# A two-layer graph network: one-hots, edge attributes and the edge weight by other engines and from PSUM

### Which function is being tuned?

```python
# layer 0 (agg: W, b, eps); layer 1 (edge MLP: W1, b1, W2, b2)
msg = relu(x[src] + edge_attr_64)                      # edges x 64
agg = segment_sum(msg, dst)
x1  = layernorm(x + relu(((1 + eps) * x + agg) @ W.T + b))

m   = relu(concat([x1[src], x1[dst], edge_weight1], axis=1) @ W1 + b1) @ W2 + b2
out = layernorm(x1 + segment_sum(m, dst))
```

### Which lines change?

In both layers `window`, the node numbers that the comparison reads, lies in PSUM instead of SBUF. In layer 0 TensorE first brings the edge attributes to PSUM (a product with the identity), and VectorE adds them from there. In layer 1 the one-hots that spread `B` are no longer turned: a DMA writes the group's `dst` numbers to 96 partitions, and ScalarE makes `relu(1 - |dst - node|)` of them in two passes, with the node number of the partition as bias. The edge weights are a 97th row of these one-hots, and the weight's row of W1 a 97th row of the window of `B`, so that the same matmul spreads both and VectorE adds once. The host lays `dst` and the weights out in that order.

```diff
@@ -122,12 +124,11 @@
         gat = sb("gat", [P, RING, TILES * D])
         msg = sb("msg", [P, RING, TILES, D + 1])
         hot = sb("hot", [P, RING, TILES, WIN])
-        ew_t = sb("ew_t", [P, RING, TILES])
-        B_win = sb("B_win", [WIN, RING, D])
-        hotT = attr[0:WIN, 0:4, :].rearrange("p (w h) (j q) -> p w (h j) q", w=2, q=P)
-        edge_term = attr[:, 4:6, :].rearrange("p w (j d) -> p w j d", d=D)
+        B_win = sb("B_win", [WIN + 1, RING, D])
+        hotT = attr[0:WIN + 1, 0:4, :].rearrange("p (w h) (j q) -> p w (h j) q", w=2, q=P)
         dst_rows = hot.ap().rearrange("p u j q -> p (u j q)")[0:HALF, 0:2 * GROUP].rearrange(
...
@@ -150,9 +151,12 @@
         z_ps = [ps(f"z_ps{w}", 512) for w in range(2)]
         wide_ps = [ps(f"wide_ps{w}", 1024) for w in range(2)]
+        window = wide_ps[1][:, BATCH:BATCH + WIN]
         waits_carried = sem("waits_carried")
         weights_in = sem("weights_in")
+        edge_row_in = sem("edge_row_in")
         rows_in = sem("rows_in")
         dst_in = sem("dst_in")
         ident_made = sem("ident_made")
...
@@ -216,7 +220,14 @@
             return ea[bass.ds(edges(t, u), GROUP), :].rearrange("(p j) d -> p (j d)", p=P)
         def ew_v(t, u):
-            return ew[bass.ds(edges(t, u), GROUP), :].rearrange("(p j) o -> p (j o)", p=P)
+            return ew[0:1, bass.ds(edges(t, u), GROUP)]
+        def dst_row_v(t, u):
+            return dst_row[0:1, bass.ds(edges(t, u), GROUP)].to_broadcast([WIN, GROUP])
+        def dst_cols(u):
+            return hotT[0:WIN, u % 2].bitcast(I32)
         def batch_v(dram, s):
             return dram[bass.ds(s * BATCH, BATCH), :].rearrange("(p c) d -> p c d", p=P)
...
@@ -312,24 +323,30 @@
             with sp.Fori(0, n_pass) as k:
                 with sp.Fori(0, TURNS) as t:
                     own = turn_no(sp, k, t)
+                    m = turn_no(sp, k + n_pass, t)
                     for u in range(RING):
-                        sp.wait_ge(term_added[u], own)
+                        sp.wait_ge(added[u], m)
                         sp.dma_start(idx[:, u, :], src_v(t, u)).then_inc(idx_in[u], 16)
-                        sp.wait_ge(term_made[u], own)
-                        sp.dma_start(ew_t[:, u, :], ew_v(t, u)).then_inc(ew_in[u], 16)
                         start = window_start(sp, k, t, u)
                         sp.wait_ge(stored, ALL_STORED)
                         sp.wait_ge(B_spread[u], own)
-                        sp.dma_start(B_win[:, u, :], B_dram[bass.ds(start, WIN), :]).then_inc(B_in[u], 16)
+                        sp.dma_start(B_win[0:WIN, u, :], B_dram[bass.ds(start, WIN), :]).then_inc(B_in[u], 16)
+                        v, c = last_user(u, own)
+                        sp.wait_ge(B_spread[v], c)
+                        sp.dma_start(dst_cols(u).rearrange("p j q -> p (j q)"), dst_row_v(t, u)
+                                     ).then_inc(dst_spread[u], 16)
+                        sp.dma_start(hotT[WIN:WIN + 1, u % 2].rearrange("p j q -> p (j q)"), ew_v(t, u)
+                                     ).then_inc(ew_in[u], 16)
         @block.gpsimd
         def _(pool):
             pool.memset(ident[:], 0.0).then_inc(ident_made, 1)
             pool.iota(iota_i[:], pattern=[[1, WIN]], base=0, channel_multiplier=0).then_inc(ident_made, 1)
-            pool.wait_ge(ident_made, 2)
+            pool.iota(lane_i[:], pattern=[[0, 1]], base=0, channel_multiplier=1).then_inc(ident_made, 1)
+            pool.wait_ge(ident_made, 3)
             pool.affine_select(out=ident[:], in_=ident[:], compare_op=ALU.not_equal, fill=1.0, base=0,
                                pattern=[[-1, P]], channel_multiplier=1).then_inc(ident_made, 1)
...
@@ -386,7 +403,8 @@
             act.dma_start(W1AB[D:D + 1, D:2 * D], zeros[0:1, 0:D]).then_inc(weights_in, 16)
             act.dma_start(W2_65[0:D, :], W2).then_inc(weights_in, 16)
             act.dma_start(W2_65[D:D + 1, :], b2).then_inc(weights_in, 16)
-            act.dma_start(w_edge[:], W1[2 * D:2 * D + 1, :].to_broadcast([P, D])).then_inc(weights_in, 16)
+            for u in range(RING):
+                act.dma_start(B_win[WIN:WIN + 1, u, :], W1[2 * D:2 * D + 1, :]).then_inc(edge_row_in, 16)
             act.dma_start(B_dram[N_PAD:COLS, :], zeros[0:WIN, 0:D]).then_inc(stored, 16)
             act.dma_start(sum1.ap().rearrange("p (r c) -> p r c", c=ZERO_COLS),
                           zeros[0:D + 1, :].unsqueeze(1).to_broadcast([D + 1, COLS // ZERO_COLS, ZERO_COLS])
...
@@ -430,20 +448,25 @@
             each_turn(act, 0, n_pass, turn0, batch0)
-            def copy_turned(own, u):
-                act.wait_ge(hot_turned[u], own + 1)
-                v, c = last_user(u, own)
-                act.wait_ge(B_spread[v], c)
-                act.activation(hotT[:, u % 2], wide_ps[u % 2][0:WIN].rearrange("p (j q) -> p j q", q=P),
-                               ACT.Copy).then_inc(hotT_made[u], 1)
+            def make_hotT(t, own, u):
+                act.wait_ge(dst_spread[u], own * 16)
+                act.activation(hotT[0:WIN, u % 2], dst_cols(u), ACT.Abs, bias=node_behind[:, bass.ds(t * RING + u, 1)]
+                               ).then_inc(far_made[u], 1)
+                act.wait_ge(far_made[u], own)
+                act.activation(hotT[0:WIN, u % 2], hotT[0:WIN, u % 2], ACT.Relu, bias=ones[0:WIN, 0:1], scale=-1.0
+                               ).then_inc(hotT_made[u], 1)
             def turn1(k, t, m, own):
-                copy_turned(own, 0)
+                make_hotT(t, own, 0)
                 for u in range(RING):
                     if u + 1 < RING:
-                        copy_turned(own, u + 1)
+                        make_hotT(t, own, u + 1)
                     relu(m, u)
+            def window_on(k):
+                act.wait_ge(window_moved, n_pass + k + 2)
+                carry_wait(act)
             def batch1(s, c, m):
...
@@ -486,8 +509,18 @@
                 mm.then_inc(proj_done, 1)
+            def lift_attr(m, u):
+                pe.wait_ge(attr_in[u], m * 16)
+                v, c = last_user(u, m)
+                pe.wait_ge(added[v], c)
+                pe.matmul(z_ps[u % 2][:], ident[:], attr[:, u, :], start=True, stop=True).then_inc(attr_up[u], 1)
             def turn0(k, t, m, own):
+                lift_attr(m, 0)
                 for u in range(RING):
+                    if u + 1 < RING:
+                        lift_attr(m, u + 1)
                     segment_sums(m, u, D)
             def batch0(s, c, m):
...
@@ -515,19 +548,12 @@
             pe.wait_ge(windows_known, 1)
             n_pass = passes(pe)
             each_turn(pe, 0, n_pass, turn0, batch0)
-            def turn_hot(m, own, u):
-                pe.wait_ge(hot_made[u], m + 1)
-                v, c = last_user(u, own)
-                pe.wait_ge(hotT_made[v], c)
-                for j in range(TILES):
-                    mm = pe.transpose(wide_ps[u % 2][0:WIN, j * P:(j + 1) * P], hot[:, u, j, :], ident[:])
-                mm.then_inc(hot_turned[u], 1)
+            pe.wait_ge(edge_row_in, 16 * RING)
             def spread_B(m, own, u):
-                pe.wait_ge(hotT_made[u], own + 1)
+                pe.wait_ge(hotT_made[u], own)
+                pe.wait_ge(ew_in[u], own * 16)
                 pe.wait_ge(B_in[u], own * 16)
                 v, c = last_user(u, m)
...
@@ -538,10 +564,7 @@
                 mm.then_inc(B_spread[u], 1)
             def turn1(k, t, m, own):
-                turn_hot(m, own, 0)
                 for u in range(RING):
-                    if u + 1 < RING:
-                        turn_hot(m, own, u + 1)
                     spread_B(m, own, u)
                     if u >= 1:
                         segment_sums(m, u - 1, D + 1)
...
@@ -566,15 +589,15 @@
             dve.tensor_reduce(low_g[:], dst_rows, AX.X, ALU.min)
             dve.tensor_reduce(high_g[:], dst_rows, AX.X, ALU.max).then_inc(dve_setup, 1)
-            dve.wait_ge(ident_made, 3)
+            dve.wait_ge(ident_made, 4)
             dve.wait_ge(dve_setup, 2)
             for h in range(2):
                 dve.tensor_scalar(diag[:, h, :], ident[0:HALF, 0:HALF], low_g[:, h:h + 1], None, ALU.mult)
                 ins = dve.tensor_scalar(diag[:, 2 + h, :], ident[0:HALF, 0:HALF], high_g[:, h:h + 1], None,
                                         ALU.mult)
             ins.then_inc(dve_setup, 1)
-            dve.tensor_copy(window[:], iota_i[:])
             dve.tensor_scalar(batch_end[:], iota_i[:, 0:BATCHES], 1.0, float(BATCH), ALU.add, ALU.mult)
+            dve.tensor_copy(lane[:], lane_i[:])
             dve.memset(low_behind[:], float(N_PAD))
             dve.memset(final_i[:], 0)
             dve.memset(msg[:, :, :, D:D + 1], 1.0)
...
@@ -589,6 +612,7 @@
                 ins = dve.tensor_tensor(span[:, h * HALF:(h + 1) * HALF], z_ps[h][:, 0:HALF],
                                         low_all[:, h * HALF:(h + 1) * HALF], ALU.subtract)
```

(68 more changed lines are left out.)

### Where does the old version spend its time?

How to read it: one execution, slowest core, us unless ns; L and a number is a source line. 1 busy time by engine, 2 the same in 40 slices (tenths; PEclk the granted TensorE clock), 3 DMA queues, 4 the chain that set the end, 5 groups by cost and what they waited for, 6 DMA issues and landing times.

```text
span 4164.8 us, 43057 instructions
## 1 busy us (share of the span) xinstructions
PE 2018.6 (48%) x11769; PEld 1877.6 (45%) x11770; DVE 1139.8 (27%) x2293; ACT 579.4 (14%) x729; POOL 3151.5 (76%) x3133
## 2 busy tenths in 40 slices
PE   1323233333323332333466665766666666566666
PEld 1323233223323332333365665765656666565565
DVE  2212122222212221222233333333333233333333
ACT  0101011011101110111111111211111121111111
POOL 6777777777777777777577777777777777777776
PEclk9555555555655555565556665566666666666565
DMA  8222222222222222222111111111111111111111
GB/s 140 60 51 60 51 60 60 53 58 60 60 54 59 60 60 51 60 60 60 30 29 32 28 32 30 30 32 32 28 32 32 28 32 32 32 28 32 31 32 26
DMA packets 275090, 188.97 MB, mean 45 GB/s; under 512 B 186961, under 2 KB 197713, under 8 KB 275077
## 3 DMA queue, kind: packets, MB, share of 16 engines
q0 software_dynamic: 100032, 102.63, 13.1%
q1 hardware_dynamic: 134848, 58.67, 5.8%
q10 hardware_dynamic: 40197, 27.53, 2.7%
HBM read 169.17 MB, written 12.87 MB: 44 GB/s over the span
## 4 chain that ended last, share of the span: by engine, by line
POOL 73%; issue 23%; ACTq 1%; DMA 1%; POOLq 1%; PE 0%; DVE 0%; DVEq 0%; ACT 0%
POOL gat L343 73%; ACTq L380 1%; DMA sum<-zeros 1%; POOLq L253 0%; PE z_ps L485 0%; PE sum_ps L478 0%; POOLq L349 0%; PE wide_ps L507 0%; DMA gat<-in_x,idx 0%; DVE x_b L664 0%; DMA gat<-A_dram,idx 0%; DMA B_dram<-AB_b 0%; DVE stats L651 0%; ACT msg L399 0%; DVE hT L685 0%
## 5 line engine op out<-in xcount | busy, mean ns | idle before, releaser
L343 POOL DMA_INDIRECT gat<-A_dram,idx x1563 | 1605.2, 1027 | 505.4 <-issue 505.4
L343 POOL DMA_INDIRECT gat<-in_x,idx x1563 | 1545.3, 989 | 486.6 <-issue 475.7
L478 PE MATMUL sum_ps<-hot,msg 128*64 128x96 f32 (+1 forms) x6272 | 989.1, 344 | 1424.5 <-ACT msg L399 1424.0
L478 PEld LDWEIGHTS sum_ps<-hot,msg 128*64 128x64 f32 (+1 forms) x6272 | 905.5, 211 | 1479.6 <-ACT msg L399 1256.2
L536 PE MATMUL z_ps<-B_win,attr 96*128 96x64 f32 x3136 | 579.8, 365 | 28.3 <-ACT attr L438 28.3
L536 PEld LDWEIGHTS z_ps<-B_win,attr 96*128 96x128 f32 x3136 | 575.1, 283 | 39.8 <-issue 38.8
L399 ACT ACTIVATE msg<-gat 128x512 f32<-128x512 f32 x392 | 245.4, 629 | 2280.7 <-DVE gat L674 1337.1
L526 PE MATMUL wide_ps<-ident,hot 128*96 128x128 f32 x1568 | 330.0, 386 | 440.9 <-DVE hot L622 440.9
L526 PEld LDWEIGHTS wide_ps<-ident,hot 128*96 128x96 f32 x1568 | 258.3, 179 | 488.9 <-DVE hot L622 337.5
L674 DVE TENSOR_TENSOR gat<-gat,attr 128x512 f32<-128x512 f32 x196 | 138.1, 705 | 1179.1 <-DMA gat<-in_x,idx 1179.1
L622 DVE TENSOR_TENSOR hot<-dst_rel,window 128x768 f32<-128x768 f32 x392 | 372.8, 951 | 97.1 <-issue 74.6
(11 more groups left out here) (64 smaller groups left out, 439.0 us busy)
## 6 DMA issues: line engine op xcount, KB each, us to landing
attr<-in_ea SPq DMA_DIRECT2D x196, 256.0 KB
gat<-in_x,idx POOLq DMA_INDIRECT x1563
gat<-A_dram,idx POOLq DMA_INDIRECT x1563
idx<-in_src SPq DMA_DIRECT2D x392, 4.0 KB
B_win<-B_dram SPq DMA_DIRECT2D x196, 24.0 KB, 1.7
sum<-zeros ACTq DMA_DIRECT2D x1, 3209.4 KB
sum<-zeros ACTq DMA_DIRECT2D x1, 3160.0 KB
x_b<-in_x ACTq DMA_DIRECT2D x14, 224.0 KB, 3.0
```

Of the source, the lines that this page charges most:

```text
L343: pool.indirect_dma_start(out=gat[:, u, j * D:(j + 1) * D], out_offset=None, in_=table[:, :], in_offset=bass.IndirectOffsetOnAxis(ap=idx[: ...
L478: mm = pe.matmul(sum_ps[u % 2][0:rows, 0:WIN], msg[:, u, j, 0:rows], hot[:, u, j, :], start=(j == 0), stop=(j == TILES - 1))
```

### How fast was the old version?

| | before |
|---|---|
| time, median of 3 runs (lowest to highest) | 4175.12 us (4166.1 to 4180.32) |
| span of the profiled execution | 4164.8 us |
| busy share: GpSimd (POOL) / TensorE (PE) / VectorE (DVE) / ScalarE (ACT) | 76% / 48% / 27% / 14% |
| chain that ended last: gathers of L343 / "issue" | 73% / 23% |
| DVE one-hot comparison, L622, x392 | 372.8 us, 951 ns each |
| DVE additions and product, SBUF inputs only: L674, L722, L714, x196 each | 138.1, 137.5, 134.5 us |
| DVE addition from PSUM, L725, x196 | 135.5 us |
| DVE normalising scaling of the batches, L664, x196 | 46.6 us |
| DVE copy of the sums, L743, x14 | 24.5 us |
| ACT copy of the turned one-hots, L438, x196 | 196.7 us, 1018 ns each |

### What did the forecast say?

The prediction took GpSimd's 3126 gathers, one after the other, to bound the kernel. From 4175 us it took 200 us of stretching and added back 40 us for the batches: 4015 us, range 3980 to 4060.

### Did it help?

Change in run time: -4.4%.

| | before | after |
|---|---|---|
| time, median (lowest to highest) | 4170.61 us (4165.48 to 4180.32), 4 runs | 3986.43 us (3985.82 to 3988.05), 4 runs |
| ratio to the runs before, with its 95% interval | | 0.9556 (0.9539 to 0.9573) |
| span of the profiled execution | 4164.8 us | 3986.2 us |
| GpSimd (POOL) busy, gathers of layer 0 / layer 1 | 1545.3 / 1605.2 us | 1476.3 / 1474.8 us |
| idle just ahead of the gathers, layer 0 / layer 1 | 486.6 / 505.4 us | 488.2 / 524.0 us |

What follows compares the result with a forecast made beforehand.

Steps and rivals of the forecast that it cites:

- the stretching: GpSimd gathers of both layers: mean time above the 944 ns median, put at 70 and 130 us, 200 us in all.
- The 40 us kept for the batches: Gathers starting under VectorE's normalising scaling (46.6 us) and copy of sums (24.5 us) wait for their end; 40 us stay.
- The load queue: Layer 1: index loads wait for an earlier group's spread; 2 us per group, 392 us on top; slower, 0.05.
- some 30 us of lead: Layer 1's loads: the ring of seven groups leaves about 30 us of lead, so held-up gathers were thought unlikely.
- What is off the path: Layer 0's identity products, layer 1's 384 KB broadcasts and ScalarE passes have 10 us per group, so add nothing.

### Why was the prediction right?

**The main cause.** The kernel is a row of 3126 gathers on GpSimd, and the change made them 199.4 us shorter in all (3150.5 to 2951.1 us), because no VectorE instruction of the loops reads two SBUF inputs any longer. In the kernel before, 429 gathers behind the setup took over 1 us instead of 0.94, and every one had started under such an instruction. 414 of them ended 0.82 us after that instruction; 15 waited for more than one, the longest through five in a row, 4.12 us. The prediction read this from the gap between the median of 944 ns and the means of 989 and 1027 ns, and put the stretching at 70 and 130 us; the change gained 69.0 and 130.4. With only the comparison's node numbers put back into SBUF the kernel took 4054.37 us, 68 more than the 3986.43 of the changed one, and the gathers were 79.7 us longer. With them in PSUM for layer 0 alone, the kernel before got 43.6 us faster. With a second comparison per group, of one SBUF input each, VectorE was busier than before the change and the time stayed at 3987.76 us. So it was the place of an operand, not the time that VectorE is busy. For the comparison this is shown by these runs; the shares of the attribute addition in layer 0 (20.3 us) and of the product and addition of layer 1 (88 us) are what is left over, and were not tried alone.

The Trainium skill says the same in "SBUF — State Buffer", section "Who interferes with whom": a VectorE instruction with two SBUF inputs contends with a GpSimd instruction that reads SBUF, and one with at most one, outside the 2-port modes, doesn't. The trace agrees, for gathers that take their indices from SBUF: 1.31 and 4.11 us under the first kind, 0.94 under the second.

**The 40 us kept for the batches** were the mis-sized term. The prediction had every gather that starts under the batches' scaling (46.9 us in all) or under their copy of the sums (24.5 us) wait for its end. Both kinds read one SBUF tensor. After the change 56 gathers started under them, the longest took 1017 ns, and together they were 0.2 us over the median: the term was worth nothing. That could have been read in the trace of the kernel before, where 58 gathers started under them and took 997 ns at most. What stretched near the batches was the row of two-input instructions right behind them: 13 gathers of layer 1, 38.9 us in all, which the change took away too.

**The load queue** was named as the strongest way to a slower kernel: the queue waits for the spread of the group two back before it goes on to the next indices, and might hold up the gathers by 2 us per group, 392 us. It trusted in some 30 us of lead of the loads. The mechanism was there: the lead was 22.7 us in the median, but 3.6 to 3.9 us at one group behind each of 13 batches. There the gather waited 1.0 to 1.5 us beyond the usual 0.30, twice followed by another 1.0, and layer 1 had 18.6 us more idle time. With its index loads moved to ScalarE the kernel took 3966.86 us and the waits were gone. The prediction's sum had no such term; it was taken as all or nothing.

**What is off the path** stayed there: the identity products (312.0 us of TensorE), the broadcasts and ScalarE's second pass (239 us more of ScalarE) left the gathers at 944 and 945 ns. Whether the broadcasts have a part in the index waits no run tells. ScalarE's passes took 1.14 and 1.15 us, near the 1 us forecast.

Together, in the profiled executions: 199.4 gained in the gathers, 18.6 given back to index waits, some 2 us at other places of GpSimd's idle time and at the tail, 178.6 left. The forecast was 160, and 4015 us against 3986.43 measured. The 40 us too many for the batches and the 18.6 us left out for the index loads have opposite signs, so the total came out nearer than the first of these terms by itself. The sum also set out from 4175 us, some 10 us above the profiled execution.

The start is 4.2 us later in the changed kernel (first gather at 8.8 against 4.6 us, behind its first index load). ScalarE issues a load of 784 KB of `dst` at 1.24 us there, ahead of the index load at 1.62; in the kernel before it does so at 1.68, behind it. All four kernels with the first order start at 8.5 to 8.8 us, both with the second at 4.6. No run moved that load by itself, so the cause isn't shown.

### What carries over to other kernels?

Where a row of GpSimd's indirect gathers bounds a kernel, compare their mean with their median: the difference times the count is a first estimate of what is taken from them, here 200 of 4165 us. Then look in the timeline for what runs over the long ones. VectorE instructions that run beside them should have at most one SBUF input; a constant operand moved to PSUM costs VectorE nothing (947 against 951 ns). When a load that the bottleneck needs shares an in-order queue with loads that wait for something else, put it ahead of them or on another queue: here that was worth another 20 us.

### What did the runs show of the hardware?

A gather doesn't always wait for VectorE to pause. Of 198 gathers that were stretched under an instruction with two SBUF inputs while another followed directly, 183 got through behind the first and ended 0.82 us after it. 13 of the other 15, each right behind a batch of nodes, waited through the whole row of four or five, up to 3.17 us beyond their 0.94. What makes the difference isn't known.

It also matters who comes first. In the kernel before, 101 gathers started within 0.05 us of the start of a two-input instruction and took 0.95 us at most. There it was VectorE that ran longer: 0.74 us instead of 0.69, and 1.01 instead of 0.95 for the comparison.

The price of one comparison isn't a constant. With the node numbers back in SBUF the comparisons cost 0.19 us each in layer 0 and 0.22 in layer 1. In layer 0 of the kernel before they cost 0.25 (48.7 us / 196). There the attribute addition of two SBUF inputs ran ahead of them; that this set another phase between comparisons and gathers is a guess that no run tried.
